# Order of low parts, evacuations and a bias addition in a convolution, attention and feed-forward kernel

**Profiler page.** One profiled execution on the slowest core, in us unless ns is written; L12 is line 12 of the kernel. 1 busy time (PEld: TensorE's weight loads), 2 busy tenths in 40 slices (PEclk: granted clock), 3 DMA queues, 4 the chain that ended last, 5 costly groups with the idle time before them and its releaser, 6 DMA issues.

```text
span 247.9 us, 4050 instructions; the slowest of 8 cores (246.9 to 247.9 us)
## 1 busy us (share of the span) xinstructions
PE 225.9 (91%) x1514; PEld 200.1 (81%) x1514; DVE 197.3 (80%) x479; ACT 116.1 (47%) x272; POOL 20.6 (8%) x26
## 2 busy tenths in 40 slices
PE   6599999999769999989999999979998999999990
PEld 6499898888669998868787887757896989989890
DVE  2799999999999999357998998977987767446443
ACT  4344333344544397677979988948102002020000
POOL 0002000000000000000030000200604040400000
PEclk9999999999979999999999999999999999999998
DMA  6995342334534466400679344994000002020022
GB/s 140 318 274 157 114 137 107 120 124 126 185 86 160 126 219 181 165 1 3 210 201 236 100 153 132 244 218 120 0 0 3 1 0 87 0 86 0 3 85 85
DMA packets 9811, 29.16 MB, mean 118 GB/s; under 512 B 1856, under 2 KB 1856, under 8 KB 9792
## 3 DMA queue, kind: packets, MB, share of 16 engines
q1 hardware_dynamic: 9216, 26.81, 35.0%
q0 software_dynamic: 576, 2.10, 4.6%
HBM read 26.80 MB, written 2.10 MB: 117 GB/s over the span
## 4 chain that ended last, share of the span: by engine, by line
PE 42%; DVE 40%; issue 8%; ACT 4%; DMA 3%; SPq 0%; POOL 0%; DVEq 0%; POOLq 0%
PE bank L1182 12%; PE bank L993 9%; DVE conv_w_kv L638 8%; DVE weight_stage L638 8%; PE bank L1087 6%; DVE x_planes L638 4%; DVE x_split L638 3%; PE bank L1078 3%; DVE scores_and_probs L735 3%; DMA weight_stage<-in_conv_w_kv 3%; PE bank L1145 2%; PE bank L1107 2%; DVE x_tile L638 2%; PE bank L1197 2%; ACT scores_and_probs L514 2%
## 5 line engine op out<-in xcount | busy, mean ns | idle before, releaser
L993 PE MATMUL bank<-x_split,conv_w_kv 128*128 128x256 f32 x384 | 53.0, 299 | 6.4 <-ACT conv_w_kv L436 5.4
L993 PEld LDWEIGHTS bank<-x_split,conv_w_kv 128*128 128x128 f32 x384 | 50.3, 204 | 9.2 <-issue 6.5
L1182 PE MATMUL bank<-ffn_w,x_T 128*128 128x512 f32 (+4 forms) x288 | 53.1, 340 | 0.0
L1182 PEld LDWEIGHTS bank<-ffn_w,x_T 128*128 128x128 f32 x288 | 46.5, 188 | 4.0
L638 DVE TENSOR_TENSOR weight_stage<-weight_stage 128x512 f32<-128x512 f32 (+1 forms) x48 | 26.5, 556 | 5.1 <-DMA weight_stage<-in_conv_w_kv 3.0
L993 PE MATMUL bank<-x_split,conv_w_q 128*128 128x256 f32 x192 | 25.3, 295 | 3.7 <-DVE conv_y L638 2.1
L993 PEld LDWEIGHTS bank<-x_split,conv_w_q 128*128 128x128 f32 x192 | 24.7, 203 | 4.3 <-DVE conv_y L638 2.5
L514 ACT ACTIVATE scores_and_probs<-scores_and_probs,score_neg_max 128x128 f32<-128x128 f32 x64 | 24.8, 390 | 3.2 <-DVE score_neg_max L740 3.2
L436 ACT ACTIVATE x_split<-x_planes 128x1024 fp32r<-128x1024 f32 x8 | 8.5, 1060 | 30.0 <-DVE x_planes L638 30.0
L735 DVE CUSTOM_DVE_ANT_0 scores_and_probs<-bank,causal_mask 128x128 f32<-128x128 f32 x64 | 14.7, 286 | 6.4 <-PE bank L1107 6.3
L638 DVE TENSOR_TENSOR conv_w_kv<-weight_stage,conv_w_kv 128x512 fp32r<-128x512 f32 (+1 forms) x24 | 19.5, 867 | 0.0
(11 more groups left out here) (98 smaller groups left out, 352.1 us busy)
## 6 DMA issues: line engine op xcount, KB each, us to landing
weight_stage<-in_conv_w_kv SPq DMA_DIRECT2D x7, 768.0 KB, 6.1
weight_stage<-in_ffn_w SPq DMA_DIRECT2D x8, 581.0 KB, 5.4
weight_stage<-in_conv_w_q SPq DMA_DIRECT2D x8, 384.0 KB, 3.7
x_raw<-in_xT SPq DMA_DIRECT2D x8, 257.0 KB, 6.1
x_tile<-in_proj_b SPq DMA_DIRECT2D x4, 512.0 KB, 6.3
x_tile<-in_x POOLq DMA_DIRECT2D x4, 512.0 KB, 7.5
out<-residual_sum SPq DMA_DIRECT2D x8, 256.0 KB, 2.4
weight_stage<-in_wv SPq DMA_DIRECT2D x2, 512.0 KB, 4.2
```

The lines of the kernel that those rows point to most:

```text
L993: last = nc.tensor.matmul(banks[ACC[e][pl // 2]][:, pl % 2 * UQ:(pl % 2 + 1) * UQ], w[:, a, pl, f * P:(f + 1) * P], xs[:, c, b, pl, :], st ...
L1182: mm = nc.tensor.matmul(ps_f[b % 2][n][:, 0:z0 - a0], x1T[:, b % 2, a, kc, :], wf[kc][c][:, a0:z0], start=(kc == 0 and i == 0), stop=(n == ...
```

**Starting point.**

- time, median of 3 runs: 249.67 us (249.55 to 249.68)
- profiled execution, its own time: 249.97 us
- its span, slowest core: 247.9 us
- TensorE busy: 225.9 us (91%)
- VectorE busy: 197.3 us (80%)
- ScalarE busy: 116.1 us (47%)
- GpSimd busy: 20.6 us (8%)
- mean granted TensorE clock of the slowest core: 0.989

**Reference program.**

```python
x = conv_general_dilated(inputs, conv_w, ...) + conv_b      # 3 taps, 1024 -> 3 * 256 channels
q, k, v = split(x, 3)                                       # then 16 heads of 64, blocks of 128 tokens
...                                                         # causal softmax attention in each block
y = (o @ wo + bo) @ proj_w + proj_b
x1 = layernorm(inputs + y)
base = x1 @ W_base.T + b_base
...                                                         # gate: softmax minus threshold, 8 experts of rank 16
out = layernorm(x1 + base + moe)
```

**Modification.** Four things move. For chunk 0 of the first sweep VectorE makes the low part of x and of the first two weight rows before it uses the third row. At the change of sweeps ScalarE evacuates two banks ahead of the high part of q's chunk 1, and VectorE's order of mixes, low parts, sums (`finish_conv`) and splits (`split_c`) is another. The sum of x1 and b_base is made by VectorE, not by GpSimd. The warm-up matmuls read a tile of zeros of their own, and GpSimd makes the mask and the identity at once, not after the first chunk.

```diff
--- before.py
+++ after.py
@@ -165,6 +165,7 @@
     ngm, ge, den, ginv = gate[:, 0:1], gate[:, 8:16], gate[:, 16:18], gate[:, 20:22]
     adapted, wts, wsum = gate[:, 24:32], gate[:, 32:40], gate[:, 40:43]
 
+    zeros = at("warm_up_zeros", [P, P], F32, B_EV)
     ident, mask = small("identity", P), small("causal_mask", P)
     xt = [small("x_tile0", DM), small("x_tile1", DM)] + xt_late
     bv = small("v_bias", HP)
@@ -399,18 +400,12 @@
             at_b = slice(2 * b + i, 2 * b + i + 1)
             nc.gpsimd.tensor_tensor(rstd[:, at_b], var_eps[:, at_b], minus_half[:], ALU.pow).then_inc(rstd_ready[i], 1)
 
-        def add_base_bias(b):
-            pool.wait_ge(x1_ready, b + 1)
-            if b >= 2:
-                pool.wait_ge(res2_ready, 3 * (b - 1))
-            nc.gpsimd.tensor_tensor(x1b[:, b % 2, :], xt[b][:], bb[:], ALU.add).then_inc(x1b_ready, 1)
-
         nc.gpsimd.memset(table[:], 0.0).then_inc(zeroed, 1)
+        nc.gpsimd.memset(zeros[:], 0.0).then_inc(zeroed, 1)
         nc.gpsimd.memset(mask[:], 0.0).then_inc(zeroed, 1)
         nc.gpsimd.memset(ident[:], 0.0).then_inc(zeroed, 1)
         nc.gpsimd.memset(minus_half[:], -0.5).then_inc(zeroed, 1)
-        pool.wait_ge(zeroed, 4)
-        pool.wait_ge(conv_used, 1)
+        pool.wait_ge(zeroed, 5)
         nc.gpsimd.affine_select(out=mask[:], in_=mask[:], compare_op=ALU.is_ge, fill=MASKED, base=0,
                                 pattern=[[-1, P]], channel_multiplier=1).then_inc(masks, 1)
         nc.gpsimd.affine_select(out=ident[:], in_=ident[:], compare_op=ALU.not_equal, fill=1.0, base=0,
@@ -418,13 +413,10 @@
         for b in range(BLK):
             add_tile(b)
         inverse_root(0, 0)
-        pool.wait_ge(bb_loaded, 16)
         for b in range(2):
-            add_base_bias(b)
             inverse_root(b + 1, 0)
         for b in range(2, BLK):
             inverse_root(b - 2, 1)
-            add_base_bias(b)
             if b + 1 < BLK:
                 inverse_root(b + 1, 0)
         for b in range(BLK - 2, BLK):
@@ -561,9 +553,9 @@
                 split_piece(c, i)
         act.wait_ge(conv_b_loaded, 16)
         hi_q(0)
-        hi_q(1)
         evacuate(0)
         evacuate(1)
+        hi_q(1)
         hi_q(2)
         split_c(0)
         split_c(1)
@@ -843,6 +835,12 @@
             dve.wait_ge(hT_hi, b + 1)
             tt(hT[:, LO, :], ps_hT(b), hT[:, HI, :].bitcast(F32), ALU.subtract).then_inc(hT_lo, 1)
 
+        def add_base_bias(b):
+            dve.wait_ge(x1_ready, b + 1)
+            if b >= 2:
+                dve.wait_ge(res2_ready, 3 * (b - 1))
+            tt(x1b[:, b % 2, :], xt[b][:], bb[:], ALU.add).then_inc(x1b_ready, 1)
+
         def second_sum(b):
             dve.wait_ge(x1b_ready, b + 1)
             if b >= 2:
@@ -867,8 +865,13 @@
                 normed_rows(b, 1, res[b % 2][:, h * ST:(h + 1) * ST]).then_inc(out_ready, 1)
 
         mix_x(0)
-        mix_w(0)
-        split_chunk(0)
+        split_x(0)
+        sum_w(0)
+        split_piece(0, 0)
+        mix_minus(0)
+        mix_plus(0)
+        split_piece(0, 1)
+        split_piece(0, 2)
         mix_x(1)
         mix_w(1)
         split_chunk(1)
@@ -877,15 +880,15 @@
             mix_w(c)
             split_chunk(c)
         mix_w(JOB["q", 0])
+        lo_q(0)
         mix_w(JOB["q", 1])
-        lo_q(0)
+        finish_conv(0)
+        finish_conv(1)
         lo_q(1)
-        finish_conv(0)
         mix_w(JOB["q", 2])
-        finish_conv(1)
+        split_c(0)
         lo_q(2)
         mix_w(JOB["q", 3])
-        split_c(0)
         split_c(1)
         lo_q(3)
         finish_conv(2)
@@ -968,6 +971,9 @@
             split_hT(b)
             if b + 1 < BLK:
                 split_xT(b + 1)
+            if b == 0:
+                dve.wait_ge(bb_loaded, 16)
+            add_base_bias(b)
         second_sum(BLK - 1)
         second_norm(BLK - 1)
 
@@ -1199,9 +1205,9 @@
             mm.then_inc(base_done, 1)
 
 
-        pe.wait_ge(zeroed, 3)
+        pe.wait_ge(zeroed, 2)
         for _ in range(WARM_UP):
-            nc.tensor.matmul(banks[7][:, 0:P], ident[:], ident[:], start=True, stop=True)
+            nc.tensor.matmul(banks[7][:, 0:P], zeros[:], zeros[:], start=True, stop=True)
         convolve(0)
         convolve(1)
         pe.wait_ge(c_lo, KV_F)
```

**Outcome.** Change in run time: +0.78%.

| | before | after |
|---|---|---|
| time, median of the runs | 249.61 us (249.52 to 249.68) | 251.75 us (251.55 to 252.12) |
| profiled execution, its own time | 249.97 us | 251.63 us |
| its span, slowest core | 247.9 us | 249.5 us |
| spans of all cores | 246.9 to 247.9 us | 248.4 to 249.5 us |

The kernel became slower: the ratio is 1.0078, with a 95% interval of 1.0066 to 1.0090.

A forecast was written before the change was run, and what follows sets the result against it. The prediction took VectorE, without idle time from 10 to 71 us, as the bound, TensorE following. Terms -1.6 - 0.2 + 3.2 - 0.8 = +0.6 us gave 250.3 us, range 249.0 to 251.8.

The forecast's parts named there:

- The two largest terms of the forecast: The q sweep at the change of sweeps, +3.2 us, and VectorE's start, -1.6 us.
- The q sweep: Change of sweeps: VectorE waits for ScalarE 1.2, 1.7 and 0.5 us, together 3.4 us; the sweep ends about 3.2 us later.
- The earlier evacuation: Change of sweeps: lets TensorE start chunk 1 up to 1 us sooner, but it then meets the late chunks.
- The start: VectorE's start: x split and first piece's low part move into waiting time; 2.1 us less about 0.5 us, -1.6 us.
- GpSimd's masks: From 10 to 71 us: GpSimd's mask work leaves the stretch where VectorE has no idle time, -0.2 us.
- The gate: Feed-forward part: GpSimd's addition overlaps gate arithmetic, one operation taking 1.07 us instead of 0.29; TensorE waits for it: -0.8 us.
- The additions on VectorE: Feed-forward part: some 1.1 us each, falling into VectorE's waits, the last barely so, before the last block's first sum.
- The strongest way that the forecast named to a time that is not slower: q sweep: TensorE, partly at low clock, may have slack against late chunks; sweep ends only 2 us later, giving 249.1 us.

**Why the prediction was right in its direction and too small in its size.**

The measured outcome is +2.1 us (249.61 to 251.75), forecast was +0.6 us (250.3), and the main cause is the one that was forecast: at the change from the first sweep of the convolution to the second, which gives q, the new orders make VectorE wait for ScalarE, 3.35 us in three waits. With both orders put back and all else of the change kept, the kernel took 247.81 us; with the new orders alone in the kernel before, it took 1.67% longer than before (253.52 and 254.38 us). The two largest terms of the forecast were off, both towards a time that was too short, and the measured time lies only 0.05 us inside the upper end of the range (251.8 us).

- **The q sweep, forecast +3.2 us.** Three waits were read out of the order of the two streams and the durations of the rows, 1.2 + 1.7 + 0.5 = 3.4 us. They measured 1.18 + 1.65 + 0.52 = 3.35 us, and the sweep, from VectorE's first mix for q to TensorE's first v projection, grew from 31.84 to 35.18 us on five cores. Moving ScalarE's high part of q's chunk 2 behind its two copies of conv_k took 1.13 us of the waiting away and 1.1 us of the sweep. The earlier evacuation did let TensorE start chunk 1 sooner, as forecast: 9.2 us after the first q mix against about 10.2 (an estimate, with 6 of the 174 multiplications before it), and it then stopped at the late chunks. What the sum left out is TensorE's clock. On the other three cores it fell to 1.2 GHz for part of the last four chunks, behind a wait of 2.1 us that the new orders make there, and the sweep took 36.05 us; that the fall costs the 0.87 us is read from which cores have both, and no run took the fall away alone. The time is that of the slowest core, and one of these three is it. So the term is +4.2 us, not 3.2: that is the step that was mis-sized most. In the kernel before the clock was low too on seven cores (0.57 to 0.73 from 70 to 74 us), but VectorE's pace hid it: their sweeps took 31.66 to 31.86 us, and that of the eighth, at 1.00, took 31.68 us, as TensorE waited there for VectorE instead (core 7 before):

```profile
80.48 6.01 PE L993 MATMUL bank<-x_split,conv_w_q 128*128 128x256 f32 x48 [0.44 <-DVE conv_w_q L638]
86.86 6.02 PE L993 MATMUL bank<-x_split,conv_w_q 128*128 128x256 f32 x48 [0.37 <-DVE conv_w_q L638]
```

  The Trainium skill, "TensorE: Matmul & The Clock Gate", Part 1, says that the throttled state is the default and that activity releases it, with 1.2 and 2.4 GHz as the two levels. The traces agree on the two levels: with VectorE's order alone put back, core 5 reads 0.50 from 70 to 76 us and 1.00 from 78 us on. Before the fall on core 0 of the changed kernel TensorE was busy 2.94 us of the 4 from 78 to 82 us and then waited until 83.05 us; but core 5, which waited as long (2.11 us), stayed at 1.00.

- **The start, forecast -1.6 us, and -0.2 us for GpSimd's masks.** The forecast let VectorE make the low parts of x and of the first weight rows in the time in which it waited for weights. With only that changed in the kernel before, the kernel gained 0.8 us (249.77 to 248.94), and 0.93 us in the mean time of the first q mix: this term was mis-sized too, by half. With everything else of the change the mark is another 0.2 us earlier, which fits the term for the masks, though they were not tried by themselves. The start's term was taken from the slowest core only, where VectorE waited 2.08 us for the first two rows of weights and 0.91 us for the third. On core 0 these waits were 1.43 and 0.43 us: the weights were there by the time that the low part of x could begin, so its 1.22 us did not vanish but pushed the first mix back from 6.46 to 7.52 us, and VectorE waited 1.12 us for ScalarE's high part of x before it. Over the eight cores before, the first wait was 1.17 to 2.30 us and the second 0.19 to 1.17, and no core had more of both together than the one that the forecast read. Between the slowest cores of the two executions the whole gain was 1.68 us, against 1.8 us forecast, but that is the gain of these two cores and not of the times.

- **The gate, forecast -0.8 us.** One small VectorE operation of the gate took 1.07 us in block 0, where GpSimd's addition of x1 and b_base overlapped it, and 0.29 us in block 1; with the addition moved to VectorE it should take 0.29 us in both. This held: the stretch that holds it shrank from 21.77 to 21.02 us, and with the addition put back on GpSimd it was 21.77 us again. The operation is not slow by itself. Before, it started at 187.66 us and ended at 188.73, GpSimd's addition having ended at 188.70, and after it took 0.29 us. The Trainium skill, "SBUF — State Buffer", section "SBUF: two separate sides", says that VectorE and GpSimd share one pair of ports and that it is an exclusive lock held for a whole instruction, which VectorE needs for some kinds of operation only. The two ends side by side, in the kernel before and with the addition put back, agree. Other small operations of VectorE in the same overlap took no longer than elsewhere (0.15 us at 187.27, 0.17 us at 187.46); why this one was held up and they were not, no run here shows.

- **The additions on VectorE, forecast as hidden, at some 1.1 us each.** They were: the one of the last block takes 1.22 us and ends 0.12 us before the first sum of that block starts. The stretch to the end did not grow (57.93 to 57.71 us).

By the runs, start, masks and gate together gave -2.0 us (249.77 to 247.81), of which 0.8 us is the gate, and the orders +3.9 us (247.81 to 251.75): +1.9 us, where +2.1 us was measured directly, against other executions of the kernel before (249.61 us). The strongest way that the forecast named to a time that is not slower, slack of TensorE against late chunks, did not come about: TensorE stopped 2.1 us for chunk 4, and the one wait on VectorE that was taken away had cost its full length. ScalarE's new order is a loss by itself: with only VectorE's order put back the kernel took 250.01 us, 2.2 us more than with both put back.

**What to carry to other kernels.**

In a stretch where an engine has no idle time, each operation that it does between asking another engine for something and using the answer is what hides that answer. An order that puts the user right behind the maker looks tidy and costs the other engine's whole duration plus whatever stands before it in that engine's stream: so write the two streams side by side and add up the waits, which here gave 3.4 us against 3.35 measured. Where new waits stop TensorE, allow for a stretch at 1.2 GHz behind them on at least one core (0.85 us here, and up to 1.3 us with VectorE's order alone put back), since the slowest core sets the time; and read a gain that comes from waiting for a DMA on several cores, not on the slowest alone.

**What the runs showed of the hardware beyond that.**

- The low clock is not the same on all cores of one execution. With one and the same program five cores of the changed kernel ran the last four chunks at 2.4 GHz and three had part of them at 1.2 GHz, in steps of 0.87 us for the sweep. With VectorE's order alone put back, the low stretch lasted about 3 us on one core and over 6 us on another, with TensorE busy for most of it, and the sweep took 32.87 or 34.2 us. What decides which core gets which was not settled.
- Busy time of TensorE says little about this: from 82 to 86 us, 2.95 us of busy time on core 0 after hold 14 multiplications with the clock at 0.65, and 3.20 us on core 5 hold 26 with it at 1.00.
- A clock of 1.00 in a stage row does not always mean 2.4 GHz at the start of a kernel. In the kernel before, core 2 reads 1.00 from 8 to 14 us, yet its multiplications there take 0.24 us each, against 0.13 us from 24 to 55 us (busy time over count). The changed kernel reads 0.74 on core 2 in the same stretch and does more in it, 39 multiplications against 20:

```profile
8.00:14.00 6.00, 4.77 (x20) 4.51 (x21) 5.30 (x7) 1.37 (x3) 0.00 (x0) 1.00 0.95 322
24.00:55.00 31.00, 28.99 (x223) 27.20 (x223) 30.45 (x46) 13.16 (x18) 0.00 (x0) 1.00 0.38 126
...
8.00:14.00 6.00, 6.00 (x39) 6.00 (x40) 5.92 (x10) 1.84 (x3) 0.00 (x0) 0.74 0.99 305
```

So the reading 1.00 there is no sign of the full clock, and the count of multiplications has to be read beside it.
